# Sorting the edges in two lots, and gathering the first lot's rows during the second lot's sort

## The diff under test

The 13 blocks are sorted as two lots, of 5 and of 8 blocks, each with a network of its own of 17 levels in place of one of 18. The first 28 steps of the second lot's network (those before its first transposition) run between the steps of the first lot's. The windows pass over each lot on its own, so there are 806 + 390 = 1196 items. POOL gathers the first lot's 320 pairs once that lot is sorted, into a ring of six stages of four pairs; SyncE's queue (SP) writes each stage to DRAM (`staged_rows`) and reads it back later into one half of the old ring (32 pairs). The second lot's 486 pairs are gathered as before, into the other half. POOL's share of the attention goes to DVE, the mix of the attention is a matmul of 512 columns in place of 256, and most of the tiles are projected between the levels of the first lot's sort. The table is written in three parts.

```diff
-    HALVES = ((0, 8), (8, NB))
+
+
+    LOTS = ((0, 5, 17, ((0, 5),)), (5, NB - 5, 17, ((0, 4), (4, NB - 5))))
+    CUT = LOTS[0][1] * BLK
...
-    NI = NP + NW - 1
+    NPA = CUT // (GT * P)
+    NWX = 2 * NW
+    NI = NP + 2 * (NW - 1)
...
+    STAGE, STAGES, AHEAD = 4, 6, 20
+    RINGA = RING // 2
+    NST = NPA // STAGE
...
-    plan = make_plan(LEVELS)
-    enters = [(n, s) for n, s in enumerate(plan) if s[0] == "enter"]
+    plans = [make_plan(lot[2]) for lot in LOTS]
+    enters = [[(n, s) for n, s in enumerate(plan) if s[0] == "enter"] for plan in plans]
...
+    staged_d = nc.dram_tensor("staged_rows", (NST, P, STAGE * GT * GW), F32).ap()
...
-        EARLY = 30
-        LATE = [(EARLY, 39), (39, T)]
+        EARLY = 6
+        late_n = len(enters[0])
+        LATE = [(EARLY + (T - EARLY) * n // late_n, EARLY + (T - EARLY) * (n + 1) // late_n) for n in range(late_n)]
+        TABLE = [(0, 24), (24, 42), (42, T)]
         CTX = [(0, 21), (21, T)]
...
+            dve.wait_ge(s_edges, 96)
+            step(dve.tensor_scalar(right.bitcast(I32), src_i, NODE_BITS, KEY_BASE, ALU.logical_shift_left, ALU.bitwise_or))
+            for lot in range(2):
+                dve.tensor_tensor(blocks(keys[0], lot).bitcast(I32), blocks(right, lot).bitcast(I32), blocks(dst_i, lot), ALU.bitwise_or).then_inc(s_key[lot], 1)
...
+            alone = next(n_ for n_, st_ in enumerate(plans[1]) if st_[0] == "enter")
+            ahead = 0
+            for n_, (kind, _, _, _) in enumerate(plans[0]):
+                if kind == "enter":
+                    for _ in range(2):
+                        if ahead < alone:
+                            sort_step(1, ahead)
+                            ahead += 1
+                sort_step(0, n_)
+            at["sorted", 0] = keys_done[0], keys_in[0]
+            sorted_lot(0)
...
+            for n_ in range(ahead, len(plans[1])):
+                _, side, k, j = plans[1][n_]
+                sort_step(1, n_)
...
+                    for c in range(NS):
+                        kc = kv[:, TS * c:TS * c + TS, 0:HID]
+                        dve.tensor_tensor(kc, kc, bcast(kmaxb[:, :], 1, TS), ALU.subtract).then_inc(s_ksub, 1)
+                if piece == (2, 4):
+                    step(dve.tensor_reduce(qst[:, 0, :], q4, AX.X, ALU.max))
+                if piece == (2, 5):
+                    step(dve.tensor_tensor(q4, q4, bcast(qst[:, 0, :], 2, MD), ALU.subtract), "qsub")
...
+                    if c == 0:
+                        dve.wait_ge(s_base, T)
+                    for t in range(*CHUNKS[c]):
+                        ins = dve.scalar_tensor_tensor(out=base[:, t, :], in0=att[:, t, :], scalar=tmpT[:, t:t + 1], in1=base[:, t, :], op0=ALU.mult, op1=ALU.add)
+                    ins.then_inc(s_scaled, 1)
...
+            at["sorted", 1] = keys_done[1], keys_in[1]
+            sorted_lot(1)
...
-                pe.matmul(ps[:, 4 + t % 2, 0:D], qT[t % 2], mixw[:, :], start=True, stop=False)
-                pe.matmul(ps[:, 4 + t % 2, 0:D], ones[0:1, :], rows_b[0:1, 0, :], start=False, stop=True).then_inc(s_mixp, 1)
+                pe.matmul(ps[:, 4 + t % 2, :], qT[t % 2], mixw[:, :], start=True, stop=False)
+                pe.matmul(ps[:, 4 + t % 2, :], ones[0:1, :], rows_b[0:1, :, :].rearrange("p a c -> p (a c)"), start=False, stop=True).then_inc(s_mixp, 1)
...
-            pool.wait_ge(s_step, at["kmaxb"])
-            for c in range(NS):
-                kc = kv[:, TS * c:TS * c + TS, 0:HID]
-                pool.tensor_tensor(kc, kc, bcast(kmaxb[:, :], 1, TS), ALU.subtract).then_inc(s_ksub, 1)
-            q4 = q_all[:, :, :].rearrange("p t (h d) -> p (t h) d", h=MH)
-            pool.wait_ge(s_step, at["qmax"])
-            pool.tensor_tensor(q4, q4, bcast(qst[:, 0, :], 2, MD), ALU.subtract).then_inc(s_soft, 1)
-            pool.wait_ge(s_step, at["qrec"])
-            pool.tensor_tensor(q4, q4, bcast(qst[:, 1, :], 2, MD), ALU.mult).then_inc(s_soft, 1)
...
+            pool.wait_ge(s_tab, 16 * len(TABLE))
             for p in range(NP):
+                n = p // STAGE
                 if p == 0:
-                    pool.wait_ge(s_step, at["dst0"])
-                if p * GT == LAST[0][1] * P:
-                    pool.wait_ge(s_step, at["dst"])
+                    pool.wait_ge(s_step, at["dst", 0])
+                if p == NPA:
+                    pool.wait_ge(s_step, at["dst", 1])
+                    for r in s_spill:
+                        pool.wait_ge(r, 16 * (NST // 2))
                 if p >= LAND:
-                    pool.wait_ge(s_ready, 2 * (p - LAND + 1))
-                if p >= RING:
-                    pool.wait_ge(s_free, p - RING + 1)
+                    pool.wait_ge(s_gat[p % LAND], 16 * GT * (p // LAND))
+                if p < NPA and p % STAGE == 0 and n >= STAGES:
+                    pool.wait_ge(s_spill[(n - STAGES) % 2], 16 * ((n - STAGES) // 2 + 1))
+                if p >= NPA + RINGA:
+                    pool.wait_ge(s_free, p - NPA - RINGA + 1)
                 for c in range(GT):
                     t = p * GT + c
-                    pool.indirect_dma_start(gat[:, p % RING, c * GW:(c + 1) * GW], None, table_d,
+                    if p < NPA:
+                        o = (p % STAGE * GT + c) * GW
+                        rows = stage[n % STAGES][:, o:o + GW]
+                    else:
+                        rows = gat[:, (p + RINGA) % RING, c * GW:(c + 1) * GW]
+                    pool.indirect_dma_start(rows, None, table_d,
                                             bass.IndirectOffsetOnAxis(ap=dst_x[:, t:t + 1], axis=0)).then_inc(s_gat[p % LAND], 16)
...
+            def spill(n):
+                for p in range(n * STAGE, (n + 1) * STAGE):
+                    sp.wait_ge(s_gat[p % LAND], 16 * GT * (p // LAND + 1))
+                if n >= 2:
+                    sp.wait_ge(s_spill[n % 2], 16 * (n // 2))
+                sp.dma_start(staged_d[n, :, :], stage[n % STAGES]).then_inc(s_spill[n % 2], 16)
+
+            def landed(n):
+                sp.wait_ge(s_stage[n % 2], 16 * (n // 2 + 1))
+                sp.sem_inc(s_ready, GT * STAGE)
+
+            def fetch(n):
+                turns = RINGA // STAGE
+                if n == 0:
+                    sp.wait_ge(s_arow, T)
+                if n == turns:
+                    sp.wait_ge(s_row, ROW_LOADS)
+                if n >= turns:
+                    sp.wait_ge(s_agg, done_by((n - turns + 1) * STAGE - 1, 1)[0])
+                sp.wait_ge(s_spill[n % 2], 16 * (n // 2 + 1))
+                r0 = n % turns * STAGE
+                sp.dma_start(gat[:, r0:r0 + STAGE, :].rearrange("p r w -> p (r w)"), staged_d[n, :, :]).then_inc(s_stage[n % 2], 16)
+                if n:
+                    landed(n - 1)
+
+
+            for n in range(NST + AHEAD):
+                if n < NST:
+                    spill(n)
+                if n == AHEAD - 4:
+                    left_terms()
+                if n >= AHEAD:
+                    fetch(n - AHEAD)
+            landed(NST - 1)
...
+            def watch(i, u):
+
+                sp.wait_ge(s_gat[u], 16 * GT * (NPA // LAND + 1) + (i - u) * (16 * GT // LAND))
+                sp.sem_inc(s_ready, GT)
+                if isinstance(i, int) and i < BEHIND - RINGA:
+                    return
+                if u == 0:
+                    done[0] = done_by(i + NPA - BEHIND, LAND)
+                sp.wait_ge(s_agg, done[0][u])
+                sp.sem_inc(s_free, 1)
+            run(sp, NP - NPA, LAND, BEHIND - RINGA, watch)
```

More of the change, by code:

```diff
@@ L77, in enter_pairs @@
             res.append((lambda x, s=first: tuple(x[:, s:end:2, c * 64:c * 64 + 64] for c in range(2)), 2 * d - 1))
-        if part[1] == nb:
+        if part[1] > last:
             res.append((lambda x: tuple(x[:, last:nb, c * 64:c * 64 + 64] for c in range(2)), 1))
         return res, None
[L81 to L91, removed]
+    u = 1 << (k - top - 1)
+    res = []
+    for q in range(nb // (2 * u)):
+        v = 2 * u * q
+        res.append((lambda x, v=v: (x[:, v:v + u, :], x[:, v + u:v + 2 * u, :]), 1 if k == levels or q % 2 else -1))
+    if k == levels and not res:
+        return [(lambda x: (x[:, 0:nb - u, :], x[:, u:nb, :]), 1)], (nb - u, u, -1)
+    return res, ((nb - 1, nb, 1) if nb % 2 else None)
 def run(eng, n, unroll, head, body):
@@ L320, in gps_layer @@
         A_M = A_S + 4 * GS * P
+        stage = ring(A_TB, STAGES, STAGE * GT * GW)
+        assert A_TB + STAGES * STAGE * GT * GW <= A_E
         away = [x.rearrange("p (s n) -> p s n", n=WN) for x in ring(A_M, 2, GS * WN)]
@@ new lines, in attention, with sort_step @@
+                    ins.then_inc(s_scaled, 1)
+            keys_done, keys_in, parts_done, entered = [1, 1], [0, 0], [[1], [1, 1]], [0, 0]
+            def sort_step(lot, n_):
+                _, nb, levels, halves = LOTS[lot]
+                kind, side, k, j = plans[lot][n_]
+                key, m, done = s_key[lot], keys_done[lot], parts_done[lot]
```

(171 more changed lines are left out.)

218 lines of the change are left out of this document (91 added, 127 removed).

## The program it belongs to

```python
edge_index = jnp.stack([src, dst])
xn = _layernorm(x, axis=-1)
# gnn: 4 heads, 64 features a head
h = xn @ W
el, er = h @ Wl.T, h @ Wr.T
e = jnp.exp(jax.nn.leaky_relu(el[src] + er[dst], negative_slope=0.2))
rowsum = jax.ops.segment_sum(e, src, num_segments=N)
w = e / jnp.maximum(rowsum, EPS)[src]
heads = [jax.ops.segment_sum(w[:, hd:hd + 1] * h[dst], src, num_segments=N) for hd in range(H)]
gnn = jax.nn.elu(jnp.stack(heads, axis=1) + b)
# mix: linear attention over all nodes, 4 heads of 32, rmsnorm at both ends
x = x + gnn + mix(xn)
# ffn: 8 experts, the best 2 of each node
x = x + moe(_layernorm(x, axis=-1))
```

## Baseline

| | |
|---|---|
| time, median of 3 executions | 3193.95 us (3191.22 to 3210.43) |
| the profiled execution | 3190.67 us |
| its span in the trace | 3188.6 us |
| busy, share of the span | PE 55%, PE weight load 46%, DVE 60%, ACT 52%, POOL 58% |
| the chain that ended last | POOL 48%, issue 16%, DVE 16%, PE 14%, ACT 3%, DMA 1% |
| mean granted clock of PE | 0.577 of full speed |

### Its profile

How to read it: one execution, slowest core, us unless ns; L and a number is a source line. 1 busy time by engine, 2 the same in 40 slices (tenths; PEclk the granted TensorE clock), 3 DMA queues, 4 the chain that set the end, 5 groups by cost and what they waited for, 6 DMA issues and landing times.

```text
span 3188.6 us, 43599 instructions
## 1 busy us (share of the span) xinstructions
PE 1752.3 (55%) x7813; PEld 1451.3 (46%) x7814; DVE 1926.5 (60%) x3848; ACT 1646.2 (52%) x5683; POOL 1847.9 (58%) x1847
## 2 busy tenths in 40 slices
PE   4735356226555555555555555555555553468993
PEld 2415233126444444444444444444444443457872
DVE  8876879966555555555555555555555555854453
ACT  4721122147666665655555666556565563654541
POOL 0030124477777777777777777777777771334543
PEclk9866555555555555555555555555555555579997
DMA  9020000011111111111111111111111114224664
GB/s 308 0 22 4 0 0 0 3 35 29 28 28 28 28 28 29 29 29 28 28 28 29 28 29 29 28 28 28 29 28 29 29 28 120 82 83 159 193 195 134
DMA packets 148281, 161.30 MB, mean 51 GB/s; under 512 B 45795, under 2 KB 115739, under 8 KB 147938
## 3 DMA queue, kind: packets, MB, share of 16 engines
q0 software_dynamic: 60992, 82.75, 11.8%
q1 hardware_dynamic: 79856, 69.82, 7.6%
q10 hardware_dynamic: 7346, 7.78, 0.8%
HBM read 101.34 MB, written 52.35 MB: 48 GB/s over the span
## 4 chain that ended last, share of the span: by engine, by line
POOL 48%; issue 16%; DVE 16%; PE 14%; ACT 3%; DMA 1%; POOLq 0%; SPq 0%; ACTq 0%; DVEq 0%
POOL arena L1614 47%; DVE arena L658 5%; DVE arena L657 4%; PE ps L1258 3%; PE ps L1274 3%; PE ps L1148 2%; PE ps L1078 1%; PE ps L1266 1%; PE ps L1250 1%; DVE arena L675 1%; PE ps L1119 1%; POOL arena L1637 1%; PE ps L1210 1%; DVE arena L703 1%; PE ps L1222 1%
## 5 line engine op out<-in xcount | busy, mean ns | idle before, releaser
L1614 POOL DMA_INDIRECT arena<-gather_table,arena x1612 | 1526.2, 947 | 493.8 <-issue 488.8
L1182 PE MATMUL ps<-arena 128*128 x4016 | 921.3, 421 | 667.5 <-DVE big L835 667.2
L1182 PEld LDWEIGHTS ps<-arena 128*128 128x128 f32 x4016 | 875.6, 331 | 716.8 <-issue 716.7
L811 DVE TENSOR_TENSOR ps<-ps,arena 128x512 f32<-128x512 f32 x502 | 325.6, 695 | 628.5 <-ACT arena L1435 624.4
L1429 ACT ACTIVATE arena<-arena,xnx 128x2 f32 x1004 | 215.1, 285 | 744.9 <-SPq L1679 744.9
L1440 ACT ACTIVATE arena<-lane,arena 128x32 f32<-128x32 f32 x2008 | 449.4, 308 | 0.0
L824 DVE TENSOR_TENSOR arena<-ps,arena 128x1024 f32<-128x1024 f32 x251 | 307.7, 1226 | 166.2 <-ACT ps L1419 166.2
L819 DVE TENSOR_TENSOR ps<-ps,arena 128x1024 f32<-128x1024 f32 x251 | 309.3, 1232 | 63.2 <-ACT arena L1440 63.1
L1172 PE MATMUL ps<-el,pick_w 48*128 x1004 | 182.2, 287 | 242.9 <-DVE ps L811 120.5
L1418 ACT ACTIVATE arena<-ps 128x1024 f32<-128x1024 f32 x251 | 252.9, 1008 | 63.5 <-issue 62.7
L1419 ACT ACTIVATE ps<-ps 128x1024 f32<-128x1024 f32 x251 | 253.5, 1010 | 0.0
(11 more groups left out here) (286 smaller groups left out, 2240.3 us busy)
## 6 DMA issues: line engine op xcount, KB each, us to landing
arena<-gather_table,arena POOLq DMA_INDIRECT x1612, 2.4
arena<-slot_rows SPq DMA_DIRECT2D x119, 128.0 KB, 2.1
expert_rows<-arena SPq DMA_DIRECT2D x119, 128.0 KB, 2.1
slot_rows<-ends_w SPq DMA_DIRECT2D x2, 4480.0 KB, 25.6
arena<-big SPq DMA_DIRECT2D x112, 56.9 KB
slot_rows<-ends_w SPq DMA_DIRECT2D x1, 6272.0 KB, 33.6
base<-in_x_dram SPq DMA_DIRECT2D x4, 1536.0 KB, 15.3
out_dram<-base SPq DMA_DIRECT2D x5, 896.0 KB
```

The costliest lines, as they stand in the source:

```text
L811: ins = dve.tensor_tensor(z5[:, :, c, :, :], row, bcast(er[:, :, c, :], 3, WN), ALU.add)
L1182: ins = pe.matmul(ps[:, 6 + u % 2, i * AW:i * AW + AW], share_w[u % 4][:, (i * GT + c) * P:(i * GT + c + 1) * P], gat[:, bass.ds(place["ag ...
L1614: pool.indirect_dma_start(gat[:, p % RING, c * GW:(c + 1) * GW], None, table_d, bass.IndirectOffsetOnAxis(ap=dst_x[:, t:t + 1], axis=0)).t ...
```

## A guess before measuring

The prediction took POOL's gathers to bound the kernel. Start of the groups (likeliest 775 us) plus 2290 us for the first lot's groups, 454 pairs of gathers and the node stage gave 3065 us, range 2980 to 3165.

## Measured

The edit saved 4.1% of the run time.

The changed kernel took 3065.47 us (median of four executions, 3059.13 to 3068.31) against 3192.59 us before (four executions); the ratio is 0.9586, with a 95% interval of 0.9561 to 0.9611. It is 127 us faster. The profiled execution has a span of 3066.3 us, against 3188.6.

What follows compares the result with a forecast made beforehand.

Steps and rivals of the forecast that it cites:

- the node stage: Last term of the forecast sum: the stage behind the gathers, still in series, 548 us.
- The gathers bind: Whole kernel before: POOL's 1612 gathers, 1.24 us apiece from 629 us, end near 2640 us; the other engines are faster.
- the last 454 pairs stay in series: Second lot's gathers: only 32 pairs can lie ready, so 454 pairs at 2.49 us remain in series, 1130 us.
- The start of the groups, 775 us: End of the sort: groups start at 700 to 860 us, likeliest 775, up from 695; gain gone at about 900.
- small steps and one chain for each lot: Sort: small steps and one chain per lot lengthen it, though network work falls from 2223 to 1989 block-steps; no size.
- POOL's attention work, once on DVE, lengthens the sort: Sort: POOL's attention work moves to DVE, already busy 57 and 74 of 80 us, and lengthens it; no separate size.
- DVE's busy 74 of 80 us: Sort in the kernel before: profile reading of DVE, taken to mean that it was already busy.
- The doubled mix lengthens the sort: Sort: the attention's mix is doubled on a PE busy 48 to 53 of 80 us, lengthening it; no separate size.
- The first lot's groups, 129 at 4.72 us or 609 us: After the groups start: (320 + 195)/4 = 129 groups run from staged rows at 4.72 us each, 609 us in series.
- leaves enough lead: Staging loop: holds POOL back before the groups start, as only some 34 stages fit ahead, but leaves enough lead.
- The way to no gain that the prediction named: Doubled mix and crowded DVE delay the groups to 900 us; staged groups starve behind spills by 50 us: about 3240 us.

## Review

### Why the prediction was right, and where its steps were not

The main cause of the 127 us is that 704 of the 1612 gathers, 884 us of POOL's series, now run before and beside the first lot's groups. Of those 884 us 764 are given back, since the other 908 gathers begin only at 1393 us where all 1612 had begun at 629. With the change kept and only the first lot's gathers held back until the second lot was sorted, the kernel took 3343.2 us, 278 us more than the 3065.5 of the change; this price holds the lag of the staging too, which the early gathers hide (the first group began 177 us later).

The prediction's sum was the start of the groups (775 us), the first lot's groups (609 us), 454 pairs of gathers (1130 us) and the node stage (548 us). That is 3062 us; it stands as 3065 in the prediction because the last three were rounded to 2290.

- **The gathers bind, and the last 454 pairs stay in series: right.** They took 1132 us (1393.0 to 2525.3), and 541 us lay behind the start of the last gather. In the change and in three kernels made from it (the first lot's gathers held back, the read-back further behind the spill, the mix at 256 columns), the time from the moment POOL went on with these pairs to the end of the span was 1673, 1673, 1676 and 1677 us, while that moment moved from 1303 to 1665 us. With POOL's stands before the groups taken away (the read-back set 34 stages behind the spill in place of 20), the kernel was not faster but took 3078.4 us: POOL stood 165 us later on instead, behind the 704th gather.

- **The start of the groups, 775 us: measured 785.5, but one of its three reasons had the wrong sign.** It was said that small steps and one chain for each lot, POOL's attention work on DVE and the doubled mix would all lengthen the sort. In the traces the start of the groups was 695.1 us before; 651.7 with only the attention moved to DVE and the mix left at 256 columns, without the output gain; 696.0 with the lots, the staging and the moved projections added to that; and 785.5 with the doubled mix, which carries the gain, as well. So the attention on DVE without the gain gives 43 us, the two lots with what comes with them cost 44 (not parted further), and the doubled mix costs 90. The step that failed is that POOL's attention work, once on DVE, lengthens the sort. In the kernel before, DVE's sort steps of 0.49 us took as long as the POOL operation beside them, which the timeline of the kernel before shows:

```profile
608.00 0.49 DVE L702 TENSOR_TENSOR arena<-arena 128x320 f32<-128x320 f32 x1
608.04 5.19 POOL L1595 TENSOR_TENSOR big<-big,tmpT 128x2816 f32<-128x2816 f32 x1 [38.39 <-DVE tmpT L619]
608.41 5.18 DVE L703 TENSOR_TENSOR arena<-arena 128x320 f32<-128x320 f32 x1
613.32 6.24 POOL L1597 TENSOR_TENSOR big<-big,rows_b 128x2816 f32<-128x2816 f32 x1
613.62 6.28 DVE L702 TENSOR_TENSOR arena<-arena 128x320 f32<-128x320 f32 x1
619.63 6.24 POOL L1599 TENSOR_TENSOR base<-base,big 128x2816 f32<-128x2816 f32 x1
619.83 6.39 DVE L703 TENSOR_TENSOR arena<-arena 128x320 f32<-128x320 f32 x1
626.26 0.49 DVE L702 TENSOR_TENSOR arena<-arena 128x320 f32<-128x320 f32 x1
```

  DVE's busy 74 of 80 us late in that sort, on which the prediction built, was thus partly a wait, and POOL's work was not free beside it: over the whole sort 604 of its steps took 408 us, and 324 once POOL's attention work was gone. The Trainium skill's page "SBUF — State Buffer", section "SBUF: two separate sides", says that a DVE operation with two SBUF inputs and a GpSimd operation that reads SBUF lock each other out for a whole instruction; these rows agree, 6.28 us beside 6.24.

- **The doubled mix lengthens the sort: right, and dearer than the rest of the rise.** In the changed kernel with the mix at 256 columns, without the gain, the time was 2985.9 us, 79.5 us less. In the kernel before, with the attention on DVE, 512 columns took 3231.8 us and 256 took 3150.0, which is 82 us; the five executions with 512 columns lay between 3201.7 and 3241.3 us, so that this price varies from one execution to the next. The attention's part as the change has it (DVE and 512 columns) is thus a loss of 39 us by itself, and the lots with the staging bring 166 (3231.8 to 3065.5).

- **The first lot's groups, 129 at 4.72 us or 609 us: 607.5 us were measured, but by two errors that cancel.** POOL did not wait for all 129. The second lot's rows go round the whole ring of 64 pairs, not only through the half that the first lot's rows leave, and the slot that POOL waited for had held pair 288 of 320; 119 groups had begun by then. And the groups were slower than the 4.72 us that was read from six of them. At their best, from 785 to 1100 us, 65 ran in 315 us, 4.85 us each, with ACT busy 95.67 of 100 us from 800 to 900 us. From 1100 to 1300 us they ran at 5.56 us, 36 in 200 us, with ACT waiting 24.6 us for rows to be read back. That the staging loop "leaves enough lead" did not hold: SP issues each read-back behind a spill, and so at the pace of the gathers, for which it waited 139 of those 200 us.

- **The way to no gain that the prediction named** (groups from 900 us and 50 us of starving behind the spills) came about in part: groups from 785.5 us, and some 25 us of starving.

That the time fell on the forecast is in part luck. The start of the groups was one estimate, with no size for any of its reasons, and the attention on DVE (43 us sooner) offset the doubled mix (90 us later); in the first lot's groups the shorter wait (119 groups in place of 129) offset the slower groups.

### What to carry to other kernels

When work of the binding engine is moved to an earlier stage, write down the moment at which the rest of its series goes on, and what sets that; here what moved that moment (the doubled mix, the start of the first gathers) moved the end, and taking away POOL's stands ahead of the groups gained nothing. A busy share can hold waits: when an operation's mean varies from 0.49 to 6 us with the same shape, look at what the other engines do beside the long ones before calling the engine full. And price each part of a change by itself: the wider mix, by which the output gain left POOL, cost 80 us, half of the 166 that the lots with the staging brought.

### What the runs showed of the hardware that was not expected

- In the kernel before, DVE's sort steps of 0.49 us took 5.18 to 6.39 us beside POOL's tensor operations of 5.19 to 6.24 us, and 604 of the sort's steps took 85 us less in all (323.6 against 408.3) once POOL's attention work was on DVE.
- It may also go the other way. In the changed kernel one gather took 9.33 us (at 553.66) and another 8.55 us (at 490.02), each beside a dense run of DVE's sort steps, while most gathers took 0.94 us. These lay in time that POOL had to spare, since it stood 89.6 us for a spill behind them. That the steps were the cause was not tried, and other gathers beside such steps took 1.0 to 1.2 us.
- In the changed kernel PE was busy 48 to 51 of 60 us in the mix and yet had a granted clock of 0.50 to 0.53, that is all but throughout its lower level of 1.2 GHz. A 512-column matmul took 1061 ns there in the median and 592 ns at its shortest. The same mix in the kernel before, with the attention on DVE, had a granted clock of 0.56 to 0.67 in its profiled execution and a median of 838 ns, and its groups began 54 us later than with 256 columns (705.5 against 651.7), where the changed kernel lost 90. So the wider mix was cheaper where the granted clock was higher; what set the clock, and whether it is all of the difference, is not shown.
